# A decoder layer on one core: the attention output projection as split-half products, and a changed order of products

## The chip, the cores and the metric

The kernel runs on one core of a Trainium2 chip. The time is the device time of one execution in microseconds (us). Several executions are taken; one more is profiled, and the profile's rows count from the first instruction of its span.

## What is computed

A decoder layer in fp32 over x of shape (8, 128, 256): three blocks, each followed by a residual and a layer norm. The first is causal self-attention with 16 heads of 16 channels; the last line of it is the projection that the change is about:

```python
Q, K, V = split_heads(Xn @ Wq + bq), split_heads(Xn @ Wk + bk), split_heads(Xn @ Wv + bv)
scores = einsum('bhqd,bhkd->bhqk', Q, K) / sqrt(D_HEAD)      # causal mask
AV = einsum('bhqk,bhkd->bhqd', softmax(scores), V)           # heads joined to (8, 128, 256)
return AV @ Wo + bo                                          # Wo is (256, 256)
x = layernorm(x + attention(x))
x = layernorm(x + long_convolution_block(ctx, ctx, x))
x = layernorm(x + gated_mlp_with_product_key_experts(x))
```

The second block convolves products of context channels with a 256-tap filter for each head, and multiplies by x.

## The kernel before

Everything is held on chip. The batch row b (0 to 7) is the unit of the attention block: 128 tokens on the partitions, 256 channels as KC = 2 chunks of 128. The convolution works on 16 heads h with two chunks c each, `conv(h, c)`, against Toeplitz tiles of the taps, and two heads are done in the step of one batch row, so the convolution of the second block fills TensorE between the pieces of the first.

Each engine has its list of calls written out by hand and runs it strictly in that order; semaphores order the engines among themselves. For b = 1 to 6, TensorE's step (lines 1403 to 1422) is: `values_transpose(b-1)`, `conv(2b,0)`, `project_keys(b+1)`, `project_queries(b+1)`, `max_transpose(b)`, `conv(2b,1)`, `out_project(b-1)`, `scores_t(b)`, `out_project2(b-1)`, `conv(2b+1,0)`, `project_values(b+1)`, `values(b,0)` and `(b,1)`, `conv(2b+1,1)`, `x_transpose(b+2)`, `values(b,2)` and `(b,3)`, `scores(b+1)`. The step of b = 7 and the cross products of the second block are written out behind it (1466 to 1499).

The other engines in a step:

- ScalarE (692 to 712): `conv_out(2b,0)`, `k_cols(b+1)`, `max_rows(b)`, `conv_out(2b,1)`, the copy of `avT` from PSUM, the exponentials `probs(b,0)` and `probs(b,1)` (line 650), `conv_out(2b+1,0)` (line 663), `probs(b,2)`, `probs(b,3)`, the roundings of keys and queries, `conv_out(2b+1,1)`, `values_out(b)` (line 659), `high_queries`, `norm_cols(b+2)`.
- GpSimd (462 to 479): `norm_low(b+1)`, the four causal masks `select(b,r)` on the exponentials (line 448; "mask 2" and "mask 3" are r = 2 and 3), `attn_rstd`, `wrap_products`, `x_bias`, `keys_queries_low(b+1)`.
- VectorE (983 to 1010): four row maxima, `attn_norm(b-1)` (writes `av`), in b = 1, 3 and 5 `skip_weights` (line 953), `q_cols(b+1)` (line 906), `kv_products(b+1,(0,))` (line 896), in b = 1 and 2 the variances of two rows (lines 882 to 960), `attn_res(b-1)` (line 938), `xhat(b+2)`, `kv_products(b+1,(1,))`, `v_rows(b+1)`, `attn_out(b-1)`.

The projection has two parts. `out_project` transposes `av` into PSUM (`avT_ps`), ScalarE copies it to SBUF, and `out_project2` multiplies it in fp32 with Wo, two calls. Its result `wo_ps` lies in the same PSUM bank as `avT_ps` and as the results of `values`; so `values(b,0)` waits until `attn_res(b-1)` has read it. `conv` has one PSUM bank: each waits for the `conv_out` of the one before.

A split product (`split_products`, line 1223) takes two operands as high and low halves in the fp32r type and adds low x high, high x high and high x low. The values projection from b = 2 on and the last block are done like that. The high half is a ScalarE copy into fp32r, the low half a subtraction. The DMA queue is SP's; Wo is its ninth load, before the loop.

Of the kernel before, what the change touches and what calls it, by code (L numbers as in the profile page):

```python
# [7 lines left out]
def decoder_layer(nc, x, ctx_in, wq, wk, wv, wo, taps, w_query, keys, down_embed, up_embed, gate_w, up_w, down_w,  # L8
# [13 lines left out]
    f32r = mybir.dt.float32r  # L22
# [3 lines left out]
    ALU = mybir.AluOpType  # L26
# [3 lines left out]
    P = 128  # L30
    B, S, D = x.shape
# [28 lines left out]
    with es:  # L60
        where = {}

        def sb(name, shape, dt=fp32):
            t = es.enter_context(nc.sbuf_tensor(name, shape, dt))
            where[name] = nc.sbuf_base - int(np.prod(shape[1:])) * (2 if dt == bf16 else 4)
            return t
# [13 lines left out]
        def at(name, home, off, shape, dt=fp32):  # L80
# [52 lines left out]
        nmT = sb("nmT", [P, P], bf16)  # L133
        mask_roll = sb("mask_roll", [P, RG, P], bf16)
        av = sb("av", [P, D])
        avT = sb("avT", [P, KC, P])
        res = sb("res", [P, D])
        negmax = sb("negmax", [P, RG, 32], bf16)
        sel_col = sb("sel_col", [P, KC * 2])
# [116 lines left out]


        names += ("scores_in_psum negmax_zeroed selector_ready max_ready max_in_psum maxT_ready scoresT_in_psum exp_ready probs_ready "
                  "PV_in_psum PV_copied PVq_in_psum av_ready avT_in_psum avT_ready wo_in_psum").split()

        names += "residual2_ready var2_ready rstd2_ready x1_ready".split()

# [105 lines left out]
        def _(pool):  # L368
# [38 lines left out]
            def keys_queries_low(b):  # L407
                if b >= 2:
                    pool.wait_ge(s["scoresT_in_psum"], b - 1)
                i = b % 2  # L410
                low(kT_lo[:, i, :, :], kT[:, i, :, :], kT_hi[:, i, :, :], (s["kT_hi_ready"], b + 1), "kT_lo_ready")
                fl = "p c e t -> p (c e t)"
                low(qT_lo[:, i, :, :, :].rearrange(fl), qT[:, i, :, :, :].rearrange(fl),
                    qT_hi[:, i, :, :, :].rearrange(fl), (s["qT_hi_ready"], b + 1), "qT_lo_ready")
# [47 lines left out]
            for b in range(B - 1):  # L462
                if FIRST_SPLIT <= b + 1:
                    norm_low(b + 1)
                if b >= 2 and 2 * b < B:
                    norm_rstd(b)
                for r in range(RG):
                    select(b, r)
                if b == 0:
                    norm_rstd(1)  # L470
                if b >= 1:
                    attn_rstd(b - 1)
                    wrap_products(b - 1)
                if b == 0:
                    pool.wait_ge(s["loaded_rows"], 16)
                    link(nc.gpsimd.iota(iota_i[:, :], pattern=[[1, NK]], base=0, channel_multiplier=0))
                    nc.gpsimd.tensor_copy(iota_f[:, :], iota_i[:, :]).then_inc(s["consts_ready"], 1)
                x_bias(b)
                keys_queries_low(b + 1)

            def wide_low(i):
                pool.wait_ge(s["weights_hi_ready"], i + 1)
# [112 lines left out]
        def _(act):  # L595
# [44 lines left out]
            def high_queries(b):  # L640
                nc.scalar.copy(qT_hi[:, b % 2, :, :, :].rearrange("p c e t -> p (c e t)"),  # L641
                               qT[:, b % 2, :, :, :].rearrange("p c e t -> p (c e t)")).then_inc(s["qT_hi_ready"], 1)
# [14 lines left out]
            def values_out(b):  # L657
                act.wait_ge(s["PV_in_psum"], RG * (b + 1))
                nc.scalar.copy(pvT, ps[:, 6, :]).then_inc(s["PV_copied"], 1)
# [25 lines left out]
            probs(0, 3)  # L685
            high_keys(1)
            high_queries(1)
            values_out(0)
            norm_cols(2)
            conv_out(1, 1)  # L690
            norm_high(2)
            for b in range(1, B - 1):
                conv_out(2 * b, 0)
                k_cols(b + 1)
                max_rows(b)
                conv_out(2 * b, 1)
                act.wait_ge(s["avT_in_psum"], b)
                nc.scalar.copy(avT[:, :, :], avT_ps).then_inc(s["avT_ready"], 1)
                probs(b, 0)
                probs(b, 1)  # L700
                conv_out(2 * b + 1, 0)
                probs(b, 2)
                probs(b, 3)
                rounded_keys(b + 1)
                rounded_queries(b + 1)
                conv_out(2 * b + 1, 1)
                high_keys(b + 1)
                values_out(b)
                high_queries(b + 1)
                if b + 2 < B:  # L710
                    norm_cols(b + 2)
                    norm_high(b + 2)
# [52 lines left out]
            conv_out(2 * B - 2, 1)  # L765
            max_rows(B - 1)
            act.wait_ge(s["avT_in_psum"], B - 1)
            nc.scalar.copy(avT[:, :, :], avT_ps).then_inc(s["avT_ready"], 1)
            conv_out(2 * B - 1, 0)
            conv_out(2 * B - 1, 1)  # L770
            for r in range(RG):
# [4 lines left out]
            wide_high(0)  # L776
            wide_high(1)
            act.wait_ge(s["avT_in_psum"], B)
            nc.scalar.copy(avT[:, :, :], avT_ps).then_inc(s["avT_ready"], 1)
            cross_query_rows(3)  # L780
            x2_cols(0)
            wide_high(2)
# [84 lines left out]
        def _(dve):  # L867
# [56 lines left out]
            def attn_norm(b):  # L924
# [4 lines left out]
                for t in range(KC):  # L929
# [2 lines left out]
                                    bc(rsum[:, :].rearrange("p (r i) -> p r i", r=RG)[:, :, 2 * t:2 * t + 2], 3, DH),  # L932
                                    ALU.mult).then_inc(s["av_ready"], 1)

            def attn_res(b):
                dve.wait_ge(s["wo_in_psum"], b + 1)
                dve.wait_ge(s["x_bias_ready"], b + 1)
                V.tensor_tensor(res[:, :], wo_ps, xb_sb[:, b, :], ALU.add).then_inc(s["residual2_ready"], 1)
                dve.wait_ge(s["residual2_ready"], b + 1)
                link(V.bn_stats(stat2[:, :], res[:, :]))  # L940
                link(V.bn_aggr(mv2[:, :], stat2[:, :]))
                V.tensor_scalar(var2[:, :], mv2[:, 1:2], EPS, None, ALU.add).then_inc(s["var2_ready"], 1)
# [40 lines left out]
            for b in range(B - 1):  # L983
                for r in range(RG):
                    row_max(b, r)
                if b >= 1:
                    attn_norm(b - 1)
                if b % 2 == 1 and (b + 1) // 2 < TG4:
                    skip_weights((b + 1) // 2)
                q_cols(b + 1)  # L990
                if b == 0:
                    dve.wait_ge(s["loaded_x1"], 16)
                    variances(2, 4)
                if b == 1:
                    dve.wait_ge(s["loaded_ctx1"], 16)
                kv_products(b + 1, (0,))
                if 1 <= b and 2 * b + 2 < B:
                    variances(2 * b + 2, 2 * b + 4)
                if b >= 1:
                    attn_res(b - 1)  # L1000
                    if b + 2 < B:
                        dve.wait_ge(s["rstd1_ready"], (b + 2) // 2 + 1)
                        xhat(b + 2)
                kv_products(b + 1, (1,))
                v_rows(b + 1)
                if b == 0:
                    dve.wait_ge(s["rstd1_ready"], 2)
                    xhat(2)
                else:
                    attn_out(b - 1)  # L1010
# [26 lines left out]
            def cross_out(b):  # L1037
                dve.wait_ge(s["rstd3_ready"], b + 1)
                V.tensor_scalar(x2[:, b, :], res2[:, b % 2, :], mv3[:, 0:1], rstd3[:, :], ALU.subtract, ALU.mult
                                ).then_inc(s["x2_ready"], 1)  # L1040

            for r in range(RG):
                row_max(B - 1, r)
            attn_norm(B - 2)
            cross_products(0, 0)
            attn_res(B - 2)
            cross_products(0, 1)
# [4 lines left out]
            cross_products(2, 0)  # L1052
            attn_norm(B - 1)
            cross_out(0)
            cross_products(2, 1)
            cross_res(1)
            attn_res(B - 1)
# [153 lines left out]
        def _(pe):  # L1211
# [126 lines left out]

            def out_project(b):
                pe.wait_ge(s["av_ready"], KC * (b + 1))  # L1340
                if b == 0:
                    pe.wait_ge(s["loaded_wo"], 16)
                for c in range(KC):
                    last = T(avT_ps[:, c, :], av[:, c * P:(c + 1) * P], ident[:, :])
                last.then_inc(s["avT_in_psum"], 1)

            def out_project2(b):
                pe.wait_ge(s["avT_ready"], b + 1)
                for c in range(KC):
                    last = M(wo_ps, avT[:, c, :], w_sb["o"][:, c, :], start=(c == 0), stop=(c == KC - 1))  # L1350
                last.then_inc(s["wo_in_psum"], 1)

            def conv(h, c):

# [48 lines left out]
            for b in range(1, B - 1):  # L1403
                values_transpose(b - 1)
                conv(2 * b, 0)
                project_keys(b + 1)
                project_queries(b + 1)
                max_transpose(b)
                conv(2 * b, 1)
                out_project(b - 1)  # L1410
                scores_t(b)
                out_project2(b - 1)
                conv(2 * b + 1, 0)
                project_values(b + 1)
                values(b, 0)
                values(b, 1)
                conv(2 * b + 1, 1)
                if b + 2 < B:
                    x_transpose(b + 2)
                values(b, 2)  # L1420
                values(b, 3)
                scores(b + 1)
# [223 lines left out]
```

## Time and profile before

| | |
|---|---|
| executions shown | 249.12, 249.14 and 250.46 us, median 249.14 |
| the profiled execution | 250.62 us, its span 248.9 us |
| mean granted TensorE clock | 0.988 |

A row of the timeline is start and length in us, engine, line, operation, the tile written and those read, partitions x elements and type, and how often it runs; in brackets the idle time of its engine before it and what ended it. L938 is line 938. PE is TensorE, PEld its weight loads, DVE VectorE, ACT ScalarE, POOL GpSimd. A row with x2 merges two instructions that follow each other. fp32 products show as two matmuls for each call.

### The profile page before, as it was taken

What the parts mean: (1) busy time and instruction counts of PE and PEld (TensorE: products, weight loads), DVE (VectorE), ACT (ScalarE), POOL (GpSimd) and SP (SyncE); (2) the same over time, 40 slices, a digit from 0 to 9 for tenths busy, and PEclk for the clock granted to TensorE, in tenths of its full rate; (3) what the DMA queues carried; (4) which work ended last, traced back from release to release, by engine and by line L of the source; (5) the groups of instructions that cost most, each with busy time, mean ns of one, the idle gap of its engine ahead of it and who ended that gap; (6) DMA issues with size and microseconds to landing.
All of it is one profiled execution on the core that took longest, in us unless ns stands there. A gap on an engine that the chain in (4) does not pass through costs nothing.

```text
span 248.9 us, 5616 instructions
## 1 busy us (share of the span) xinstructions
PE 232.9 (94%) x2117; PEld 191.0 (77%) x2117; DVE 189.4 (76%) x474; ACT 125.4 (50%) x297; POOL 142.6 (57%) x213
## 2 busy tenths in 40 slices
PE   7597999999999999999799999999999999999991
PEld 2464777686867675779699978888887889999990
DVE  3486979798789855799779528999999976767654
ACT  2367576858586776545553677433683422111100
POOL 3857476868494959865877891222436663444301
PEclk9999999999999999999989999999999999999997
DMA  6996000000000017430000000000000000000011
GB/s 165 390 350 185 4 3 3 3 3 0 3 3 0 4 38 303 144 111 3 1 0 3 0 4 0 1 0 0 3 1 0 0 3 0 21 24 21 24 40 44
DMA packets 9210, 11.84 MB, mean 48 GB/s; under 512 B 864, under 2 KB 8032, under 8 KB 9184
## 3 DMA queue, kind: packets, MB, share of 16 engines
q1 hardware_dynamic: 8896, 11.21, 13.5%
q10 hardware_dynamic: 288, 0.27, 0.6%
q8 instruction: 17, 0.28, 0.5%
q14 instruction: 9, 0.07, 0.1%
HBM read 10.43 MB, written 1.05 MB: 46 GB/s over the span
## 4 chain that ended last, share of the span: by engine, by line
PE 67%; DVE 11%; POOL 9%; ACT 5%; issue 5%; DMA 1%; POOLq 0%; ACTq 0%; DVEq 0%
PE ps L1226 10%; PE ps L1228 10%; PE ps L1227 10%; PE ps L1366 7%; PE ps L1236 6%; PE ps L1440 5%; PE ps L1329 3%; PE ps L1350 3%; POOL pT L448 2%; PE ps L1313 2%; ACT xnT L606 2%; PE ps L1463 2%; PE ps L1510 1%; PE ps L1572 1%; ACT qT_hi L641 1%
## 5 line engine op out<-in xcount | busy, mean ns | idle before, releaser
L448 POOL TENSOR_SCALAR_AFFINE_SELECT pT<-pT 128x512 f32<-128x512 f32 x32 | 23.7, 765 | 24.9 <-ACT pT L650 24.9
L1366 PE MATMUL ps<-kv,toep 128*128 128x288 f32 x96 | 30.0, 422 | 0.2 <-ACT Y L663 0.2
L573 POOL TENSOR_TENSOR hT_lo<-gs,hT_hi 128x512 fp32r<-128x512 f32 x9 | 12.2, 1355 | 30.3 <-ACT hT_hi L803 30.3
L921 DVE TENSOR_REDUCE negmax<-ps 128x4 bf16<-128x512 f32 x32 | 19.9, 683 | 1.8 <-PE ps L1285 1.8
L663 ACT COPY Y<-ps 128x320 f32<-128x320 f32 x32 | 14.4, 448 | 13.3 <-PE ps L1366 13.2
L650 ACT ACTIVATE pT<-ps 128x512 f32<-128x512 f32 x32 | 17.3, 601 | 4.6 <-PE ps L1313 4.6
L1366 PEld LDWEIGHTS ps<-kv,toep 128*128 128x128 f32 x96 | 16.2, 189 | 4.3 <-issue 1.8
L798 ACT ACTIVATE gs<-ps 128x512 f32<-128x512 f32 x16 | 9.6, 600 | 19.6 <-PE ps L1228 19.6
L568 POOL TENSOR_TENSOR rstd<-var,power 128x1 f32<-128x1 f32 x8 | 4.4, 549 | 25.4 <-DVE var L1180 25.4
L853 ACT CAST cT_hi<-ps 128x512 fp32r<-128x512 f32 x8 | 4.7, 586 | 27.8 <-PE ps L1572 27.8
L1226 PE MATMUL ps<-down_hi,hT_lo 128*128 128x256 f32 x64 | 18.2, 284 | 0.0
L1227 PE MATMUL ps<-down_hi,hT_hi 128*128 128x256 f32 x64 | 18.0, 281 | 0.0
L1228 PE MATMUL ps<-down_lo,hT_hi 128*128 128x256 f32 x64 | 17.9, 279 | 0.0
L1073 DVE TENSOR_TENSOR gs<-ps,gs 128x512 f32<-128x512 f32 x16 | 11.0, 690 | 6.5 <-ACT gs L798 6.3
L1440 PE MATMUL ps<-ident,kk 128*128 128x128 f32 x112 | 14.8, 291 | 0.0
L906 DVE TENSOR_SCALAR qT<-ps,col_sb,head_sel 128x128 f32<-128x128 f32 x32 | 10.9, 402 | 4.7 <-PE ps L1236 4.4
L1440 PEld LDWEIGHTS ps<-ident,kk 128*128 128x128 f32 x112 | 14.3, 208 | 0.1
L896 DVE TENSOR_TENSOR kv<-kk 128x640 f32<-128x640 f32 x14 | 14.0, 1002 | 0.0
L1440 PE MATMUL ps<-ident,kv 128*128 128x128 f32 x112 | 13.4, 276 | 0.1
L1440 PEld LDWEIGHTS ps<-ident,kv 128*128 128x128 f32 x112 | 12.9, 192 | 0.3 <-POOL kv L495 0.3
L1226 PE MATMUL ps<-x2T_hi,gate_lo 128*128 128x512 f32 x32 | 13.0, 407 | 0.0
L1228 PE MATMUL ps<-x2T_lo,gate_hi 128*128 128x512 f32 x32 | 12.7, 397 | 0.0
(218 smaller groups left out, 738.7 us busy)
## 6 DMA issues: line engine op xcount, KB each, us to landing
toep<-in_L_xattn_ssm_kernel SPq DMA_DIRECT2D x4, 512.0 KB, 9.4
kk<-in_ctx SPq DMA_DIRECT2D x1, 1152.0 KB, 9.7
gate_sb<-in_L_ffn_gate_w SPq DMA_DIRECT2D x1, 1024.0 KB, 5.1
up_sb<-in_L_ffn_up_w SPq DMA_DIRECT2D x1, 1024.0 KB, 8.4
down_sb<-in_L_ffn_down_w SPq DMA_DIRECT2D x1, 1024.0 KB, 5.6
out<-y_out SPq DMA_DIRECT2D x8, 128.0 KB, 1.7
x_sb<-in_x SPq DMA_DIRECT2D x1, 768.0 KB, 11.1
deT<-in_L_ffn_down_embed SPq DMA_DIRECT2D x1, 512.0 KB, 7.1
```

Source lines behind the costliest of these rows:

```text
L448: nc.gpsimd.affine_select(out=pT[:, r, :, :, :].rearrange("p t e q -> p (t e) q"), in_=pT[:, r, :, :, :].rearrange("p t e q -> p (t e) q") ...
L573: nc.gpsimd.tensor_tensor(hT_lo[:, m, 512 * g:512 * (g + 1)], gs[:, u % 3, :], hT_hi[:, m, 512 * g:512 * (g + 1)], ALU.subtract).then_inc( ...
L650: nc.scalar.activation(pT[:, r, :, :, :].rearrange("p t e q -> p (t e q)"), sc_ps[:, r, :], ACT.Exp).then_inc(s["exp_ready"], 1)
L663: nc.scalar.copy(Y[:, c, h, :, :, WR:YW].rearrange("p b d i -> p (b d) i"), conv_ps.rearrange("p (b i) -> p b i", i=HD)).then_inc(s["Y_rea ...
L896: V.tensor_tensor(kv[:, b % 2, c, :, :, :, :].rearrange("p h b d i -> p (h b) d i"), view(src, [[KW, 2 * B], [0, ND], [1, HD]]), view(src, ...
L921: V.tensor_reduce(negmax[:, r, 0:KC * 2], sc_ps[:, r, :].rearrange("p (h k) -> p h k", k=P), AX.X, ALU.max, negate=True).then_inc(s["max_r ...
L1226: M(dst, a_lo, b_hi, start=(start and i == 0), stop=False)
L1227: M(dst, a_hi, b_hi, start=False, stop=False)
L1228: last = M(dst, a_hi, b_lo, start=False, stop=(stop and i == len(terms) - 1))
L1236: last = M(dst[:, c, :], w_sb[w][:, k, cs], xnT[:, b % 2, k, :], start=(k == 0), stop=(k == KC - 1))
L1366: last = M(conv_ps.rearrange("p (b n) -> p b n", n=NPR)[:, :, 0:NU], toep[:, h, d * P:(d + 1) * P], kv[:, h // 2 % 2, k, h % 2, :, :, :].r ...
L1440: last = M(ps[:, 4 + b % 2, c * P:(c + 1) * P], z[b % 2][:, c, t, :, :].rearrange("p h j -> p (h j)"), ident[:, :], start=(t == 0), stop=( ...
```

## The change

Wo is split once into `wo_hi` (ScalarE, after `high_queries(1)`) and `wo_lo` (GpSimd, at the end of the step of b = 0). In each step ScalarE's copy writes the high half `avT_hi`, and a new VectorE function `attn_low` subtracts it from `avT_ps` for the low half. `out_project2` waits for that low half and does three products for each chunk, six in all, in place of two fp32 products. The new tiles lie in the space of `x2T_hi`, which is written only after the last projection. In the loop `project_values(b+1)` now comes ahead of `conv(2b+1,0)`.

```diff
+        avT_hi = sb("avT_hi", [P, KC, P], f32r)
+        avT_lo = at("avT_lo", "x2T_hi", 0, [P, KC, P], f32r)
+        wo_hi = at("wo_hi", "x2T_hi", KC * P, [P, KC, D], f32r)
+        wo_lo = at("wo_lo", "x2T_hi", KC * P + KC * D, [P, KC, D], f32r)
...
                 keys_queries_low(b + 1)
+                if b == 0:
+                    low(wo_lo[:, :, :], w_sb["o"][:, :, :], wo_hi[:, :, :], (s["wo_hi_ready"], 1), "wo_lo_ready")
...
             high_queries(1)
+            act.wait_ge(s["loaded_wo"], 16)
+            nc.scalar.copy(wo_hi[:, :, :], w_sb["o"][:, :, :]).then_inc(s["wo_hi_ready"], 1)
             values_out(0)
...
-                nc.scalar.copy(avT[:, :, :], avT_ps).then_inc(s["avT_ready"], 1)
+                nc.scalar.copy(avT_hi[:, :, :], avT_ps).then_inc(s["avT_hi_ready"], 1)
...
+            def attn_low(b):
+                dve.wait_ge(s["avT_hi_ready"], b + 1)
+                V.tensor_tensor(avT_lo[:, :, :], avT_ps, avT_hi[:, :, :], ALU.subtract
+                                ).then_inc(s["avT_lo_ready"], 1)
...
                 q_cols(b + 1)
+                if b >= 1:
+                    attn_low(b - 1)
...
             attn_norm(B - 2)
+            attn_low(B - 2)
             cross_products(0, 0)
...
             cross_out(0)
+            attn_low(B - 1)
             cross_products(2, 1)
...
             def out_project2(b):
-                pe.wait_ge(s["avT_ready"], b + 1)
-                for c in range(KC):
-                    last = M(wo_ps, avT[:, c, :], w_sb["o"][:, c, :], start=(c == 0), stop=(c == KC - 1))
-                last.then_inc(s["wo_in_psum"], 1)
+                pe.wait_ge(s["avT_lo_ready"], b + 1)
+                if b == 0:
+                    pe.wait_ge(s["wo_lo_ready"], 1)
+                split_products(wo_ps, [(avT_hi[:, c, :], avT_lo[:, c, :], wo_hi[:, c, :], wo_lo[:, c, :])
+                                       for c in range(KC)]).then_inc(s["wo_in_psum"], 1)
...
                 out_project2(b - 1)
+                project_values(b + 1)
                 conv(2 * b + 1, 0)
-                project_values(b + 1)
                 values(b, 0)
```

## Rows read from the trace of the kernel before

**Rows 1.** The page: busy time, share of the span and instructions of each engine

```profile
PE 232.9 (94%) x2117; PEld 191.0 (77%) x2117; DVE 189.4 (76%) x474; ACT 125.4 (50%) x297; POOL 142.6 (57%) x213
```

**Rows 2.** The chain that ended last: start, us, what; step b = 4

```profile
61.34 2.05 PE ps L1236 x16
...
65.95 1.06 PE ps L1350 x4
67.01 0.48 PE ps L1366 x2
...
68.21 0.57 PE ps L1329 x16
...
72.77 2.05 PE ps L1236 x16
```

**Rows 3.** Timeline of step b = 4, all engines

```profile
65.01 0.37 ACT L698 COPY avT<-ps 128x256 f32<-128x256 f32 x1
...
67.05 0.42 DVE L938 TENSOR_TENSOR res<-ps,xb_sb 128x256 f32<-128x256 f32 x1 [1.52 <-PE ps L1350]
...
67.53 0.46 ACT L663 COPY Y<-ps 128x320 f32<-128x320 f32 x1 [0.44 <-PE ps L1366]
...
68.54 1.81 POOL L448 TENSOR_SCALAR_AFFINE_SELECT pT<-pT 128x512 f32<-128x512 f32 x2 [0.64 <-ACT pT L650]
68.60 1.26 DVE L896 TENSOR_TENSOR kv<-kk 128x640 f32<-128x640 f32 x1
...
69.99 0.45 ACT L663 COPY Y<-ps 128x320 f32<-128x320 f32 x1 [0.21 <-PE ps L1366]
...
70.41 0.16 PEld L1329 LDWEIGHTS ps<-pT,vext 128*32 128x32 f32 x8 [0.15 <-POOL pT L448]
...
70.90 0.59 ACT L659 COPY pT<-ps 128x512 f32<-128x512 f32 x1 [0.17 <-PE ps L1329]
```

**Rows 4.** Timeline, ScalarE and GpSimd, ahead of the loop and in step b = 1

```profile
23.95 0.59 ACT L659 COPY pT<-ps 128x512 f32<-128x512 f32 x1 [1.30 <-PE ps L1329]
...
32.30 1.24 POOL L448 TENSOR_SCALAR_AFFINE_SELECT pT<-pT 128x512 f32<-128x512 f32 x2 [4.50 <-ACT pT L650]
```

**Rows 5.** Timeline of VectorE, step b = 5

```profile
76.03 1.36 DVE L906 TENSOR_SCALAR qT<-ps,col_sb,head_sel 128x128 f32<-128x128 f32 x4
77.31 0.81 DVE L896 TENSOR_TENSOR kv<-kk 128x640 f32<-128x640 f32 x1
```

**Rows 6.** Timeline of GpSimd and VectorE, step b = 6

```profile
89.54 1.23 POOL L448 TENSOR_SCALAR_AFFINE_SELECT pT<-pT 128x512 f32<-128x512 f32 x2 [2.94 <-ACT pT L650]
...
91.12 0.82 DVE L896 TENSOR_TENSOR kv<-kk 128x640 f32<-128x640 f32 x1
...
91.40 1.62 POOL L448 TENSOR_SCALAR_AFFINE_SELECT pT<-pT 128x512 f32<-128x512 f32 x2 [0.62 <-ACT pT L650]
```

**Rows 7.** Timeline of VectorE and ScalarE, step b = 1

```profile
30.34 0.81 DVE L896 TENSOR_TENSOR kv<-kk 128x640 f32<-128x640 f32 x1
30.64 0.38 ACT L698 COPY avT<-ps 128x256 f32<-128x256 f32 x1
...
32.68 0.42 DVE L938 TENSOR_TENSOR res<-ps,xb_sb 128x256 f32<-128x256 f32 x1 [0.23 <-PE ps L1350]
```

**Rows 8.** Timeline behind the loop, all engines

```profile
111.49 0.81 DVE L1023 TENSOR_TENSOR kk<-Y,ps 128x640 f32<-128x640 f32 x1
111.56 0.37 ACT L779 COPY avT<-ps 128x256 f32<-128x256 f32 x1 [2.42 <-PE ps L1344]
...
118.44 0.45 POOL L495 TENSOR_TENSOR kv<-kv 128x128 f32<-128x128 f32 x1 [0.68 <-DVE kv L1026]
118.86 2.50 POOL L484 TENSOR_TENSOR gate_lo<-gate_sb,gate_hi 128x512 fp32r<-128x512 f32 x2
...
122.70 0.41 PE L1453 MATMUL ps<-ident,xb_sb 128*128 128x128 f32 x2 [1.71 <-ACT x2T_hi L734]
```

**Rows 9.** Busy time of each engine (and instructions), granted clock, DMA share, GB/s of one stretch

```profile
123.00:127.00 4.00, 3.95 (x22) 3.87 (x21) 3.90 (x10) 3.59 (x13) 3.44 (x6) 0.57 0.00 0
```

More of the change, by code:

```diff
@@ L135, in decoder_layer @@
         av = sb("av", [P, D])
-        avT = sb("avT", [P, KC, P])
+        avT_hi = sb("avT_hi", [P, KC, P], f32r)
+        avT_lo = at("avT_lo", "x2T_hi", 0, [P, KC, P], f32r)
+        wo_hi = at("wo_hi", "x2T_hi", KC * P, [P, KC, D], f32r)
+        wo_lo = at("wo_lo", "x2T_hi", KC * P + KC * D, [P, KC, D], f32r)
         res = sb("res", [P, D])
@@ L258, in decoder_layer @@
         names += ("scores_in_psum negmax_zeroed selector_ready max_ready max_in_psum maxT_ready scoresT_in_psum exp_ready probs_ready "
-                  "PV_in_psum PV_copied PVq_in_psum av_ready avT_in_psum avT_ready wo_in_psum").split()
+                  "PV_in_psum PV_copied PVq_in_psum av_ready avT_in_psum avT_hi_ready avT_lo_ready wo_hi_ready wo_lo_ready wo_in_psum").split()
         names += "residual2_ready var2_ready rstd2_ready x1_ready".split()
@@ L767, in _ @@
             act.wait_ge(s["avT_in_psum"], B - 1)
-            nc.scalar.copy(avT[:, :, :], avT_ps).then_inc(s["avT_ready"], 1)
+            nc.scalar.copy(avT_hi[:, :, :], avT_ps).then_inc(s["avT_hi_ready"], 1)
             conv_out(2 * B - 1, 0)
@@ L778, in _ @@
             act.wait_ge(s["avT_in_psum"], B)
-            nc.scalar.copy(avT[:, :, :], avT_ps).then_inc(s["avT_ready"], 1)
+            nc.scalar.copy(avT_hi[:, :, :], avT_ps).then_inc(s["avT_hi_ready"], 1)
             cross_query_rows(3)
@@ L1340, in out_project @@
                 pe.wait_ge(s["av_ready"], KC * (b + 1))
-                if b == 0:
-                    pe.wait_ge(s["loaded_wo"], 16)
                 for c in range(KC):
```

## The prediction

> **What bounds the kernel now.** I read the page's busy times first: TensorE is busy for 94% of the span, the other engines for 50 to 76% [rows 1]. Then the chain of waits: through the batch loop it stays on TensorE, and one step of the loop takes 72.77 - 61.34 = 11.43 us [rows 2]. In it the old projection stands with 1.06 us, the convolution after it with 0.48, and the six split products of the values projection fill the gap from 67.49 to 68.21, 0.72 us [rows 2]. So far this looks like a kernel in which any TensorE time saved is won.
>
> The timeline of the same step shows that it isn't. After `conv(2b+1,0)` ends at 67.49, ScalarE, which had waited 0.44 us for it, copies it out, runs exponentials 2 and 3, and GpSimd, which had waited 0.64 us for exponential 2, masks the two (`select`). TensorE waits 0.15 us for the second mask before `values(b,3)`; ScalarE waits 0.17 us for that before `values_out` [rows 3]. Behind it come the roundings and `norm_cols`, for which the next step's key projection waits. This second chain starts at the very convolution that the change moves. Its slack is thin: ScalarE idles 0.21 + 0.17 = 0.38 us between that copy and `values_out` (67.53 to 70.90, so 2.99 us of work) [rows 3], and the mask chain has none.
>
> **The change part by part.** *Preparing Wo.* One 128x512 ScalarE rounding stands ahead of `values_out(0)`, where ScalarE idles 1.30 us, and one 128x512 GpSimd subtraction ahead of a 4.50 us idle stretch [rows 4]. ScalarE's 128x512 copy of `values_out` takes 0.59 us [rows 3], two GpSimd subtractions of that size 2.50, so 1.25 each [rows 8]; both fit, so I take 0. Without that cover it is 0.59 + 1.25 = 1.84 us, once. No row shows when Wo lands; if it is late, the same 1.30 us is used up first.
>
> *The products.* Two fp32 products (1.06 us) become six fp32r products of the shape and form that the values projection runs in 0.72 us [rows 2]. The saving is 1.06 - 0.72 = 0.34 us per batch, 2.7 us for eight. Bounds: 0, if the six behind a wait took as long as the two, and 0.34, as these six run without a gap.
>
> *The low half.* `attn_low` is a VectorE subtraction of one PSUM and one SBUF operand, 128x256: `res` has just these operands and takes 0.42 us [rows 3]. Bounds: 0.37 us, ScalarE's copy of the tile [rows 3], and 0.82, the 128x640 product [rows 6]. It waits for `avT_hi`, and VectorE runs in order, so `kv_products(b+1,0)`, the variances and `attn_res` queue behind it. In even steps (b = 4, 6) the copy ends at 65.38, the subtraction at about 65.85, and TensorE comes to the projection at 65.95 [rows 2, 3]: no stall. In b = 3 and 5 `skip_weights` makes `q_cols` last until 77.39, when TensorE is already there (65.95 + 11.43 = 77.38) and the copy done (65.38 + 11.43 = 76.81) [rows 5]. The low half takes the place of the product at 77.31 [rows 5] and ends at 77.73; with 0.04 us to TensorE that is 77.77: 0.39 us of stall. That outweighs the 0.34 saved.
>
> *The swapped order.* The values projection now stands ahead of the convolution, so the convolution ends 0.72 - 0.34 = 0.38 us later in an even step and 0.39 + 0.38 = 0.77 later in an odd one. All of the second chain moves with it.
>
> Even step b = 4: ScalarE reaches `values_out` at 67.53 + 0.38 + 2.99 = 70.90, where it started before. For the masks one thing changes. In the old order `kv_products(b+1,1)` issues 0.06 us after mask 2 starts (68.60 and 68.54); the pair of masks takes 1.81 us, the product 1.26 [rows 3]. In b = 6 the product takes 0.82 us, and the pair ends at 93.02, 1.08 us after it [rows 6]. So the second mask waits for the product. Now `res` comes 0.34 us earlier, the product runs from 68.26 to 69.08, ahead of mask 2 (released at 68.54 + 0.38 = 68.92), and the pair ends near 69.08 + 1.08 = 70.16 instead of 70.35. The step is then ScalarE's: 0. In b = 6 the product is over before the pair, which alone takes 1.23 us, and GpSimd's masks and what follows set the end: 91.40 + 0.38 + 1.23 = 93.01 against 93.02 [rows 6], -0.01. An even step wins nothing.
>
> The Trainium skill ("SBUF — State Buffer", "Who interferes with whom") says that VectorE with two SBUF inputs and GpSimd reading SBUF exclude each other for a whole instruction; the pair's 1.08 us after the product agrees. Were they only to share, b = 1 and 2 below would cost nothing and the sum would give 250.5; by the rule it stands.
>
> Odd steps: in b = 3 ScalarE's 0.38 us of idle time is used up and `values_out` comes 0.77 - 0.38 = 0.39 late. In b = 5 VectorE is 0.2 us ahead, since the masks of b = 4, and with them `values`, `scores` and the row maxima, ended 0.2 earlier: +0.19.
>
> Steps b = 1 and 2 also have the variances in front of `res`. The product of b = 1 started at 30.34; now it follows the low half, which the copy lets start at about 31.06 and end at 31.48, so it starts near 31.42, 1.08 later (rows overlap by some 0.08 us, as in rows 5); `res` waited 0.23 us and so comes 0.85 us late, and `kv_products(b+1,1)`, 1.55 us behind `res`, at 35.08 [rows 7]. Mask 2, which stood near 34.25 (68.54 less three steps), is released 0.38 later and runs until about 35.2, so the product waits behind it: it goes between the masks as before, the pair keeps its 1.81 us, and `values(b,3)` comes 0.38 late. If mask 3 goes first it is 0. b = 2 has the same pieces. Two steps: +0.76 (0 to 0.76).
>
> *The end of the loop.* `attn_low(6)` falls where VectorE idles. `attn_low(7)` doesn't: VectorE would start `cross_products(2,1)` at 111.49, but `avT` ends at 111.93 [rows 8]. So it waits to 111.97, works to 112.39, and the product starts at 112.31: +0.82 (0.34, the work alone, if the copy came earlier). VectorE is the chain from 105 to 118; at its end GpSimd waits 0.68 us for it [rows 8], then two subtractions, a ScalarE rounding and `x2_cols(1)` follow, for which TensorE waits 1.71 us [rows 8]. All of it lands on the path.
>
> **Sum.** 0 - 0.01 + 0.39 + 0.19 + 0.76 + 0.82 = +2.15 us, with the 8 x 0.34 of saved TensorE time already used up in it. The profiled execution took 250.62 us, 1.72 more than its span, so it would take 252.8. The runs shown have a median of 249.14 (249.12, 249.14, 250.46), so the profiled one is like the longest. After the 1.71 us of idle TensorE, its granted clock drops to the lower level, 1.2 GHz, between 123 and 127 us: it is 0.57 of full speed on the mean, which loses 4 x 0.43 = 1.7 us of TensorE work [rows 9]. That is about the 1.3 to 1.5 us between the long and the short executions, so I take the median to be without it: 249.14 + 2.15 = 251.3 us.
>
> **Rivals.** *TensorE alone decides.* If the later convolution is absorbed, the eight savings come through: 249.14 - 2.7 = 246.4 us. For it: 94% busy, the chain on TensorE. Against it: the 0.15 and 0.17 us waits of rows 3, which leave no room. It decides from the point where ScalarE and GpSimd could take the convolution 0.38 us later without moving `values(b,3)`. Chance 0.15.
>
> *The product stays between the masks in every step.* If `res` isn't earlier, the two even steps lose 0.38 each, and the odd ones 0.77 each instead of 0.39 and 0.19: 0.38 + 0.39 + 0.38 + 0.58 = 1.73 more, so 253.0 us. For it: the present order is 0.06 us from either case. Against: `res` waited 1.52 us for the projection in even steps [rows 3]. Chance 0.15.
>
> *The clock drops in every run.* The idle stretch ahead of it grows by up to 0.8 us; with the drop in the median 251.3 + 1.4 = 252.7 us. For it: it fell after 1.71 us. Against: two of the runs shown seem to be without it. Chance 0.15.
>
> *Only the tail is lost.* Mask 3 wins the port in b = 1 and 2, and in b = 3 and 5 VectorE arrives early enough not to stall TensorE (0.39 us, `q_cols` being all that stands ahead): 249.14 + 0.82 = 250.0. For it: TensorE's idle time in b = 4 was as small as 0.15 us. Against: [rows 5]. Chance 0.2.
>
> **Numbers.** My forecast keeps 0.35, with a range of its own of 250.3 to 252.3 (0.8 less to 1.0 more: b = 1 and 2 at 0, or the even steps not winning the masks back). The range of 8 in 10 reaches from 247.0, just above the first rival, to 253.2, just above the second. About 1% is what a measurement of this kernel can tell from no change, so 246.65 and 251.63 are the marks: faster 0.13 (most of the first rival), slower 0.40 (the second and third, and a third of the forecast's own case), within 0.47.
>
> **What would show it.** Right: in the profile after, a step of the loop near 11.4 us in b = 4 and near 11.8 in b = 1, 2, 3; VectorE waiting about 0.4 us ahead of `attn_low(7)`; TensorE waiting for `attn_low` in b = 3 and 5; ScalarE waiting longer for `conv(2b+1,0)`; mask 2 behind the product in b = 4. Wrong: a step of 11.1 us or less, or TensorE waiting less at `values(b,3)` while the convolution still comes later. A first `res` or `values` delayed by Wo's halves would show a cost that I took as nothing.

## The result and the profile after

| | before | after |
|---|---|---|
| median | 249.13 us | 253.54 us |
| executions | 249.11, 249.12, 249.14, 250.46 us | 252.06, 253.45, 253.63, 253.70 us |
| profiled execution, its span | 250.62 us, 248.9 us | 253.70 us, 252.0 us |
| mean granted TensorE clock of it | 0.988 | 0.988 |

The time after is 1.0153 times that before, with a 95% interval of 1.011 to 1.0196: the change makes the kernel slower, by about 1.5%. The executions of either kernel lie at two levels some 1.4 us apart, one with and one without a fall of TensorE's granted clock behind its idle stretch near the end. Like against like that is +2.94 us (252.06 to 249.12) and +3.08 us (the two profiled executions).

The first line of the page after, which answers to [rows 1]:

```profile
PE 233.6 (93%) x2133; PEld 190.3 (76%) x2133; DVE 192.9 (77%) x482; ACT 124.9 (50%) x298; POOL 142.9 (57%) x214
```

TensorE is no less busy than before, although two full-precision products gave way to six cheaper ones in each batch. The chain of waits of step b = 4 after, beside [rows 2] (start, us, what):

```profile
62.52 2.05 PE ps L1252 x16
...
66.38 0.77 PE ps L1329 x23
67.14 0.33 PE ps L1242
67.47 0.12 PE ps L1243
...
68.64 0.12 PE ps L1244
68.76 0.48 PE ps L1381 x2
69.25 0.57 PE ps L1345 x16
```

The first split product behind the score products takes 0.33 us in the chain, each of the other eleven 0.12. All twelve take 68.76 - 67.14 = 1.62 us, where the projection (1.06) and the values projection (0.72) took 1.78. So the projection saves 0.14 to 0.16 us, not 0.34.

The timeline of step b = 4 after, all engines, beside [rows 3]:

```profile
66.19 0.38 ACT L705 CAST avT_hi<-ps 128x256 fp32r<-128x256 f32 x1
...
66.60 0.42 DVE L944 TENSOR_TENSOR avT_lo<-ps,avT_hi 128x256 fp32r<-128x256 f32 x1 [0.62 <-ACT avT_hi L705]
...
67.08 0.39 PE L1242 MATMUL ps<-wo_hi,avT_lo 128*128 128x256 f32 x1
...
69.29 0.45 ACT L668 COPY Y<-ps 128x320 f32<-128x320 f32 x1 [1.01 <-PE ps L1381]
...
69.64 0.82 DVE L903 TENSOR_TENSOR kv<-kk 128x640 f32<-128x640 f32 x1
...
70.29 1.25 POOL L451 TENSOR_SCALAR_AFFINE_SELECT pT<-pT 128x512 f32<-128x512 f32 x2 [1.21 <-ACT pT L655]
...
72.09 0.59 ACT L664 COPY pT<-ps 128x512 f32<-128x512 f32 x1
...
73.95 0.38 PE L1252 MATMUL ps<-xnT,w_k 128*128 128x128 f32 x1
```

`avT_lo` is ready in time. The copy of the convolution waits 1.01 us for TensorE, where it waited 0.44 before: the convolution ends 0.57 us later. From that copy to `values_out` it is now 72.09 - 69.29 = 2.80 us without a wait, before 70.90 - 67.53 = 3.37 [rows 3]. So ScalarE's slack was 0.57 us, and just that is used up: the step takes 73.95 - 62.52 = 11.43 us, as before.

The same views, step by step, give a table of lengths in us. A step runs from its first key projection to the next; "b = 6" runs from there to the first product of the fusion with the cross queries (`kv<-Y`), "end" from that to the last GpSimd term of batch 3 (118.44 in [rows 8]):

| kernel | b=1 | b=2 | b=3 | b=4 | b=5 | b=6 | end |
|---|---|---|---|---|---|---|---|
| before | 11.32 | 11.52 | 11.43 | 11.43 | 11.43 | 21.25 | 12.99 |
| after | 11.49 | 11.59 | 12.14 | 11.43 | 12.27 | 21.43 | 13.83 |
| difference | +0.17 | +0.07 | +0.71 | 0.00 | +0.84 | +0.18 | +0.84 |

These are 2.81 us of the 3.1 us by which the span grew. Of the rest, 0.23 us lies ahead of step 1 (27.07 and 27.30), and isn't the change's: 0.22 of it is there at the very first key projection (8.25 and 8.47), and the step of b = 0, in which Wo is split, takes 12.08 us in both.

Steps b = 3 and 5 after, TensorE, ScalarE, VectorE and GpSimd in the timeline:

```profile
54.05 0.37 ACT L705 CAST avT_hi<-ps 128x256 fp32r<-128x256 f32 x1
...
55.18 0.41 DVE L944 TENSOR_TENSOR avT_lo<-ps,avT_hi 128x256 fp32r<-128x256 f32 x1
...
55.64 0.39 PE L1242 MATMUL ps<-wo_hi,avT_lo 128*128 128x256 f32 x1 [0.64 <-DVE avT_lo L944]
...
57.85 0.45 ACT L668 COPY Y<-ps 128x320 f32<-128x320 f32 x1 [1.72 <-PE ps L1381]
...
78.99 0.39 PE L1242 MATMUL ps<-wo_hi,avT_lo 128*128 128x256 f32 x1 [0.41 <-DVE avT_lo L944]
...
81.19 0.45 ACT L668 COPY Y<-ps 128x320 f32<-128x320 f32 x1 [1.48 <-PE ps L1381]
...
81.58 0.41 DVE L895 TENSOR_SCALAR xh<-x_sb,mv,rstd 128x256 f32<-128x256 f32 x1 [0.29 <-issue]
...
81.91 0.82 DVE L903 TENSOR_TENSOR kv<-kk 128x640 f32<-128x640 f32 x1
82.20 1.61 POOL L451 TENSOR_SCALAR_AFFINE_SELECT pT<-pT 128x512 f32<-128x512 f32 x2 [1.45 <-ACT pT L655]
...
84.36 0.59 ACT L664 COPY pT<-ps 128x512 f32<-128x512 f32 x1 [0.29 <-PE ps L1345]
```

In b = 3 the convolution's copy waits 1.72 - 0.44 = 1.28 us longer than in [rows 3]; less the slack of 0.57 that is 0.71, the whole of that step's loss. In b = 5 it is 1.04, so 0.47; the other 0.37 us is that `values_out` comes 84.36 - 81.19 = 3.17 us behind the copy instead of 2.80, since VectorE stands still for 0.29 us, its product reaches into mask 2, and the pair of masks takes 1.61 us.

Behind the loop (VectorE, ScalarE, GpSimd and TensorE after, beside [rows 8]):

```profile
113.76 0.37 ACT L786 CAST avT_hi<-ps 128x256 fp32r<-128x256 f32 x1 [2.42 <-PE ps L1358]
...
114.17 0.42 DVE L944 TENSOR_TENSOR avT_lo<-ps,avT_hi 128x256 fp32r<-128x256 f32 x1 [0.40 <-ACT avT_hi L786]
...
114.51 0.81 DVE L1037 TENSOR_TENSOR kk<-Y,ps 128x640 f32<-128x640 f32 x1
...
121.48 0.46 POOL L500 TENSOR_TENSOR kv<-kv 128x128 f32<-128x128 f32 x1 [0.68 <-DVE kv L1040]
...
125.73 0.41 PE L1468 MATMUL ps<-ident,xb_sb 128*128 128x128 f32 x2 [1.70 <-ACT x2T_hi L741]
```

VectorE waits 0.40 us for the last high half and works 0.42; the last term on GpSimd follows 13.83 us after the stretch began. TensorE then idles as long as before, 1.70 us, and in the 4 us that answer to [rows 9] the granted clock is the same 0.57:

```profile
126.00:130.00 4.00, 3.95 (x21) 3.85 (x20) 3.90 (x10) 3.59 (x13) 3.44 (x6) 0.57 0.00 0
```

### The profile page after: what moved, and what is told of

Its sections match the earlier page's. It is cut to its first block, busy times and chain, and to the rows that moved or that the text cites. A ratio compares the mean times of both kernels' runs of the same rounds, so it can differ in the third digit from the quotient of the medians.

```text
span 252.0 us, 5658 instructions
## 1 busy us (share of the span) xinstructions
PE 233.6 (93%) x2133; PEld 190.3 (76%) x2133; DVE 192.9 (77%) x482; ACT 124.9 (50%) x298; POOL 142.9 (57%) x214
## 4 chain that ended last, share of the span: by engine, by line
PE 64%; DVE 17%; POOL 7%; ACT 6%; issue 5%; POOLq 0%; ACTq 0%; DVEq 0%
PE ps L1242 11%; PE ps L1243 11%; PE ps L1244 11%; PE ps L1455 7%; PE ps L1381 4%; PE ps L1252 4%; DVE negmax L928 3%; POOL pT L451 3%; PE ps L1389 2%; DVE toep L965 2%; DVE qT L913 2%; PE ps L1345 2%; PE ps L1478 2%; PE ps L1329 2%; ACT xnT L611 2%
## 5 line engine op out<-in xcount | busy, mean ns | idle before, releaser
L451 POOL TENSOR_SCALAR_AFFINE_SELECT pT<-pT 128x512 f32<-128x512 f32 x32 | 21.6, 698 | 26.5 <-ACT pT L655 26.5
L1345 PE MATMUL ps<-pT,vext 128*32 128x128 f32 x256 | 11.3, 281 | 1.8 <-POOL pT L451 0.9
```

The costliest lines, as they stand in the source:

```text
L451: nc.gpsimd.affine_select(out=pT[:, r, :, :, :].rearrange("p t e q -> p (t e) q"), in_=pT[:, r, :, :, :].rearrange("p t e q -> p (t e) q") ...
L1345: last = M(ps[32 * i:32 * i + 32, 6, r * P:(r + 1) * P], vext[:, b % 2, h, :], pT[:, r, t, e, :], start=True, stop=True)
```

## The experiments

The theory after the comparison (A): the order costs 0.57 us of lateness in each step, which the slack just covers; VectorE, late in b = 3 and 5 because of `skip_weights`, stalls TensorE and goes past the slack; `attn_low(7)` lengthens the end. The rival (B): the projection itself, with its extra dependence on ScalarE and VectorE, costs what it gains, wherever it stands. In the first four runs the kernel before took 249.31 us, in the last four 249.30.

**The old order with the new products** (`e1_conv_first`, from the kernel after):

```diff
-                project_values(b + 1)
                 conv(2 * b + 1, 0)
+                project_values(b + 1)
```

> The changed kernel with the old order: the convolution ahead of the values projection, all else as changed. Theory A (three separate prices: the swapped order uses up ScalarE's idle time, the late low half stalls TensorE in b = 3 and 5, and the last low half sits on VectorE's chain): the convolution ends 0.72 us earlier in every step, the stalls of 0.64 and 0.41 us in b = 3 and 5 then fit in ScalarE's idle time, all steps of the loop return to 11.3 to 11.5 us, and only the 0.84 us behind the loop are left: span near 250.0 us instead of 252.0. Rival B (the low half itself, its VectorE time and its wait, is the price in the loop, whatever the order): b = 3 and 5 stay above 11.9 us, span 251.5 or more.

Measured: 250.33 us, ratio 1.0039 (1.0016 to 1.0062). The steps from b = 1 are 11.49, 11.67, 11.44, 11.29 and 11.65 us, the end 13.83. The even step b = 4 now gains the 0.14 us that the projection saves. In b = 5 TensorE still waits 0.41 us for the low half. That this stall would fit in ScalarE's idle time was a miss: the step pays for it, and +0.22 is the stall less the saving, within 0.05. In b = 3 the stall is short, since `skip_weights` is: the first weight load waits 0.29 us for the low half, but its product starts only 0.09 us behind the last score product (54.95 and 54.86). That eats the saving, so the step takes 11.44 us, before's length. Timeline of VectorE and TensorE, steps 3 and 5:

```profile
52.16 1.13 DVE L965 SCALAR_TENSOR_TENSOR toep<-anti,row_sb,toep 128x128 f32<-128x128 f32 x4
...
78.00 0.38 PE L1242 MATMUL ps<-wo_hi,avT_lo 128*128 128x256 f32 x1 [0.41 <-DVE avT_lo L944]
```

The same four in b = 3 of the kernel after:

```profile
52.37 1.61 DVE L965 SCALAR_TENSOR_TENSOR toep<-anti,row_sb,toep 128x128 f32<-128x128 f32 x4
```

They take 1.61 us there, beside two GpSimd subtractions, of `qT` until 52.56 and of `xnT` from 52.52 to 53.31; in e1 both are over by 52.03, ahead of them. So (A) holds for the order, and (B) falls: where the low half is in time, the new projection is cheaper. A late low half costs in either order.

**The order alone** (`e2_order_only`, from the kernel before, with its full-precision products):

```diff
-                conv(2 * b + 1, 0)
                 project_values(b + 1)
+                conv(2 * b + 1, 0)
```

> The kernel before with the swapped order alone, the projection still two fp32 products. Theory A: the convolution ends 0.72 us later in each step, against about 0.57 us of idle time on ScalarE, so each of six steps loses 0.15 us and the last one, where GpSimd's masks lead on, 0.5 or more: span 250.0 to 250.3 instead of 248.9. Rival B: the order costs nothing by itself (span 248.9). Rival C: the order is most of the 3 us (span above 251).

Measured: 250.97 us, ratio 1.0047 (1.002 to 1.0074); b = 3, 4 and 5 take 11.57, 11.58 and 11.58, b = 6 21.57 (+0.32, where 0.5 or more was expected), the end 13.00. The timeline of b = 4:

```profile
68.69 0.46 ACT L663 COPY Y<-ps 128x320 f32<-128x320 f32 x1 [1.16 <-PE ps L1366]
...
71.50 0.59 ACT L659 COPY pT<-ps 128x512 f32<-128x512 f32 x1
```

The copy waits 1.16 - 0.44 = 0.72 us longer, just the values projection; 0.72 - 0.57 = 0.15, which is what each step loses. The slack has been measured twice. Up to the end of b = 6 the order alone costs 79.42 - 78.38 = 1.04 us, the new products alone (e1) 0.27, both together 1.97: 0.66 us more than the sum. By steps that is 0.56 and 0.47 more in b = 3 and 5, and 0.15 and 0.21 less in b = 1 and 2. In b = 3 it is the stall of 0.64 us, which in e1 is nearly gone; in b = 5 mostly the 0.37 us after VectorE's pause, which in e1 delays nothing, as its masks go ahead of the product.

**The last low half behind the product it delays** (`e3_low_late`, from after):

```diff
-            attn_low(B - 1)
             cross_products(2, 1)
+            attn_low(B - 1)
```

> The changed kernel with the last low half moved on VectorE's list from ahead of the second half of the cross products of row 2 to behind it. Theory A: VectorE no longer waits 0.40 us and no longer works 0.42 us on its chain ahead of that product, but the low half's own 0.34 us stays in the chain ahead of the next one; of the 0.84 us lost behind the loop 0.4 to 0.8 come back: span 251.2 to 251.6. Rival: what follows the last projection (its residual and norm) then comes late instead, and nothing is won: span 252.0.

Measured: 251.49 us, ratio 1.0077 (1.0043 to 1.0111). Steps b = 1 to 6 are those of the kernel after within 0.01 us, and the end takes 13.34 instead of 13.83: the wait is gone, and the work remains (timeline behind the loop):

```profile
114.32 0.54 DVE L1040 TENSOR_TENSOR kk<-Y,ps 128x384 f32<-128x384 f32 x1
114.78 0.41 DVE L944 TENSOR_TENSOR avT_lo<-ps,avT_hi 128x256 fp32r<-128x256 f32 x1
...
125.14 0.41 PE L1468 MATMUL ps<-ident,xb_sb 128*128 128x128 f32 x2 [1.33 <-ACT x2T_hi L741]
```

TensorE's idle stretch shrinks to 1.33 us, and no execution of this kernel shows the fall of the clock (251.46 to 251.76).

**The convolution's weights out of the way** (`e4_skip_late`, from after):

```diff
-                if b % 2 == 1 and (b + 1) // 2 < TG4:
-                    skip_weights((b + 1) // 2)
                 q_cols(b + 1)
...
                 v_rows(b + 1)
+                if b % 2 == 1 and (b + 1) // 2 < TG4:
+                    skip_weights((b + 1) // 2)
```

> The changed kernel with the skip weights of b = 1, 3 and 5 moved on VectorE's list from ahead of the query columns to behind the value rows, where VectorE idles 1.3 us; the order of products stays swapped. Theory A: the low half is ready when TensorE comes for it, its waits of 0.64 and 0.41 us go, b = 3 and 5 fall from 12.14 and 12.27 to 11.4 to 11.6 us, span 250.6. Rival C (the order is the price): the two steps stay near 12 us.

Measured: 251.91 us, ratio 1.0107 (1.0061 to 1.0153). b = 3 falls from 12.14 to 11.49 and b = 5 from 12.27 to 11.48; in both, VectorE now waits 0.62 us for ScalarE's high half, TensorE doesn't wait for the low half, and the 0.29 us pause of b = 5 is gone (timeline of b = 5):

```profile
77.85 0.42 DVE L944 TENSOR_TENSOR avT_lo<-ps,avT_hi 128x256 fp32r<-128x256 f32 x1 [0.62 <-ACT avT_hi L705]
...
78.33 0.38 PE L1242 MATMUL ps<-wo_hi,avT_lo 128*128 128x256 f32 x1
```

So `skip_weights` is what made the low half late. In b = 1, where VectorE has no idle time in which to put it, the move costs 0.31 us more, and in b = 2 0.12.

**All causes out at once** (`e5_low_in_time`, from after): e1's order, e3's place of `attn_low(B - 1)`, and

```diff
-                if b % 2 == 1 and (b + 1) // 2 < TG4:
-                    skip_weights((b + 1) // 2)
+                if b == 1:
+                    skip_weights(1)
...
-                if 1 <= b and 2 * b + 2 < B:
-                    variances(2 * b + 2, 2 * b + 4)
...
                 v_rows(b + 1)
+                if b in (0, 2):
+                    variances(4 + b, 6 + b)
+                if b in (3, 5):
+                    skip_weights((b + 1) // 2)
```

> The six split products stay, the convolution part is back ahead of the values projection, attn_low(7) stands behind cross_products(2,1), skip_weights of steps 3 and 5 stand behind the copy of the value rows, and the variances of later batches stand in steps 0 and 2, so that VectorE reaches each attn_low when ScalarE has its high half ready. Theory: the loss was the order (0.57 us late per step against 0.57 us of slack at best) and VectorE's lateness in two steps; with both gone the 0.16 us that a projection saves shows in each of five steps, so the loop from 27.1 to the first kv<-Y product is 78.4 - 5 x 0.16 = about 77.6 us, the stretch from there to the batch-3 tree 13.3 us against 13.0, and the kernel 0.3 to 0.6 us faster than before's 249.1 (248.5 to 248.8). Rival: the split products themselves are worth nothing in a step because another engine sets it; then the loop is 78.4 us or more and the time 249.4 or more.

Measured: 248.58 us, ratio 0.9943 (0.992 to 0.9965): faster than both kernels. Like against like, without the fall of the clock, it is 0.6 us (248.58 to the 249.1 of the lower level); the ratio shows more because a part of before's executions have the fall. The steps take 11.17, 11.28, 11.30, 11.28 and 11.28 us, b = 6 21.12, the end 13.33. Every step gains the saving of its projection, 0.13 to 0.15 us (0.24 in b = 2), and no execution shows the fall of the clock. The chain of waits of b = 4 prices the projection by itself:

```profile
64.73 0.77 PE ps L1331 x22
65.49 0.33 PE ps L1244
65.82 0.12 PE ps L1245
...
66.29 0.12 PE ps L1246
66.41 0.48 PE ps L1383 x2
66.89 0.12 PE ps L1244
...
67.61 0.57 PE ps L1347 x16
```

The six take 66.41 - 65.49 = 0.92 us, against 1.06 for the two before. The values projection, six of the same form behind the convolution, takes 67.61 - 66.89 = 0.72.

**The last projection in full precision** (`e6_fp32_last`, as e5 but for what follows; ScalarE copies the last `avT` in full precision, to `avT_full`):

```diff
+                if b == B - 1:
+                    pe.wait_ge(s["avT_hi_ready"], B)
+                    for c in range(KC):
+                        last = M(wo_ps, avT_full[:, c, :], w_sb["o"][:, c, :], start=(c == 0), stop=(c == KC - 1))
+                    last.then_inc(s["wo_in_psum"], 1)
+                    return
...
-            attn_low(B - 1)
```

> As e5_low_in_time, but the last batch's projection stays two full-precision products and has no attn_low. Theory: the stretch behind the loop is then before's 13.0 us again, where TensorE had time to spare and VectorE none; loop about 77.6 us as in e5; the kernel 0.7 to 0.9 us faster than before where the clock stays up (248.3), and 0.3 us less than e5 in its stretch. The 1.7 us idle stretch of TensorE ahead of the third x2 transposition is back, and with it the clock's fall in a part of the executions (249.8 there). Rival: the stretch does not come back to 13.0 us, so that something other than attn_low(7) lengthened it.

Measured: 248.15 us, ratio 0.9929 (0.9902 to 0.9956), the fastest of all; like against like it is 1.0 us. The end is 13.01 us, before's, and the steps are e5's within 0.01 us. The expectation that the clock falls in some executions was not met: the idle stretch is back, and all six lie at 247.96 to 248.19. At before's rate of falls, six without one can be chance. TensorE's row behind the loop:

```profile
121.75 0.41 PE L1476 MATMUL ps<-ident,xb_sb 128*128 128x128 f32 x2 [1.71 <-ACT x2T_hi L742]
```

**Only the VectorE work moved** (`e8_values_alone_moved`, from the kernel before, the control for e5 and e6: the variances in steps 0 and 2, nothing of the change).

> The kernel before with only the variances of batches 4 to 7 moved to steps 0 and 2, nothing of the change: the control for e5 and e6. Theory: no change, 249.1 and 250.5, steps of 11.43 us, since TensorE's chain sets them. Rival: what e5 gains comes from the moved VectorE work alone; then this kernel is as much faster as e5.

Measured: 249.85 us, ratio 1.0005 (0.9981 to 1.003). Steps of 11.33, 11.51, 11.42, 11.43 and 11.42 us, before's within 0.01: what e5 gains doesn't come from the moved variances. The `skip_weights` of b = 3 and 5, which e5 moves too, were not moved here; that move alone was not tried, but before's b = 4, which has none, takes the same 11.43 us. The variances matter only with the low half in front of them: in b = 1 and 2 e1, whose variances stand where after's do, takes 11.49 and 11.67 us, e5 11.17 and 11.28.

**TensorE's idle stretch filled** (`e9_before_filled`, from the kernel before; the products' result is not used):

```diff
                 cross_sum(b, 1)
+                if b == 3:
+                    pe.wait_ge(s["var3_ready"], 3)
+                    for _ in range(6):
+                        M(ps[:, 4, :], ones_bf[:, :], bc(ones_bf[:, :], 1, 4), start=True, stop=True)
                 x2_transpose(b - 1)
```

> The kernel before with six 512-column bf16 products of ones into a bank whose sums have been read, in TensorE's 1.7 us idle stretch ahead of the third x2 transposition; their result is not used. Theory: the two levels of before's times (249.1 and 250.5) are the clock falling behind that idle stretch in some executions and not in others; filled, it does not fall, and all executions lie at 249.1 to 249.4. Rival: the two levels have another cause; then a third of the executions are at 250.5 still, with a granted clock near 0.99.

Measured: 249.19 us, all twelve executions between 248.92 and 249.56, while 17 of the 46 of the kernel before that ran beside these experiments are above 250.3. TensorE's rows, then the same 4 us as in [rows 9]:

```profile
120.79 1.46 PE L1501 MATMUL ps<-ones_bf 128*128 128x512 bf16 x6
122.66 0.41 PE L1453 MATMUL ps<-ident,xb_sb 128*128 128x128 f32 x2 [0.42 <-ACT x2T_hi L734]
```

```profile
123.00:127.00 4.00, 3.95 (x36) 3.91 (x36) 3.90 (x11) 3.56 (x12) 3.44 (x6) 1.00 0.00 0
```

The clock stays at its upper level, 2.4 GHz, and TensorE runs 36 instructions in these 4 us instead of 22. One row doesn't prove it, since the profiled execution of e8 keeps the clock up in these 4 us too (1.00, 35 instructions) behind an unfilled 1.71 us; the twelve executions do. So the upper of the two levels of before's times is the clock's fall behind this idle stretch.

## Why the prediction was right and wrong

The forecast was 251.3 us, +2.15. The median is 253.54, 0.34 us above the range; by the ratio, 1.0153 x 249.13 = 252.9, it is inside. "Within 1%" had the largest chance, 0.47, and what came was slower by over 1%, which had 0.40. By the steps:

| term | forecast | measured |
|---|---|---|
| Wo's halves | 0 | 0 on the path |
| b = 1, b = 2 | +0.38 each | +0.17, +0.07 |
| b = 3 | +0.39 | +0.71 |
| b = 4 | 0 | 0.00 |
| b = 5 | +0.19 | +0.84 |
| b = 6 | -0.01 | +0.18 |
| the end | +0.82 | +0.84 |
| sum | +2.15 | +2.81 |

That the sums are this near is partly luck: b = 1 and 2 were put 0.52 us too dear, b = 3, 5 and 6 together 1.16 us too cheap.

**Right: what bounds the step, and what the order costs.** That a second chain starts at the convolution, and that a TensorE saving behind which the convolution comes later buys nothing, is shown by b = 4 (0.00), by e2 (the order alone loses) and by e1 (in b = 4 and 6 the old order gives the 0.14 back). The rival "TensorE alone decides" fell with that: no step of the kernel after is shorter than before's. The rival with the product between the masks in every step fell too: the second pair of masks takes 1.25 us in b = 4, where it took 1.81.

**Right: the end.** 0.82 us were forecast for `attn_low(7)`, 0.34 of it the work and the rest the wait. e3 takes the wait away and leaves 13.34 - 12.99 = 0.35; e6 takes both away and leaves 13.01.

**Wrong: the saving.** The step that failed is "1.06 - 0.72 = 0.34 us per batch". The 0.72 was read from products that follow the convolution; behind the score products (32*128 in their rows, where these are 128*128) the first one takes 0.33 instead of 0.12. The old projection paid the same: followed one by one in the chain of waits, its four instructions of b = 4 take 0.41, 0.22, 0.21 and 0.22 us. So 1.06 held these 0.2 us and 0.72 didn't. The six take 0.92, and the saving is 0.14. For the convolution, that is 0.19 us more lateness than forecast: 0.57 instead of 0.38. In b = 6, which the masks end, it is the whole difference: 91.40 + 0.57 + 1.23 = 93.20 in the place of 93.01, so +0.18 instead of -0.01.

**Wrong: the slack, and the two errors cancel in b = 4.** "ScalarE idles 0.21 + 0.17 = 0.38 us" counted the waits of two rows. When they close, the next row also starts before the one ahead has ended, by 0.12 us at the second copy (71.40, the rounding ends at 71.52) and 0.08 at `values_out` (72.09, 72.17), and the copy-to-`values_out` stretch shrank by 0.57. With 0.57 late and 0.57 slack the even step comes out at 0, by the forecast's route though not by its sizes.

**Wrong: b = 3 and b = 5.** The stall was seen, with its cause (e4), but put at 0.39 us where b = 3 shows 0.64: `skip_weights` took 1.61 us there instead of before's 1.47, and started 0.09 later in its step. In b = 5, "VectorE is 0.2 us ahead" failed: with the convolution 0.57 late the masks of b = 4 ended no earlier than before (70.29 + 1.25 - 62.52 = 9.02 us into the step, 68.54 + 1.81 - 61.34 = 9.01 before), so there was no lead. That gives 0.47; the other 0.37 goes with VectorE's 0.29 us pause ahead of `xhat`, which the forecast didn't have and whose cause is open.

**Wrong: b = 1 and 2.** There the forecast took the masks to stay split around the product. They went together, ahead of it (timeline of b = 1 after):

```profile
34.25 0.65 PE L1345 MATMUL ps<-pT,vext 128*32 128x128 f32 x16 [0.32 <-DVE res L950]
...
34.90 0.84 DVE L895 TENSOR_SCALAR xh<-x_sb,mv,rstd 128x256 f32<-128x256 f32 x1
34.97 1.27 POOL L451 TENSOR_SCALAR_AFFINE_SELECT pT<-pT 128x512 f32<-128x512 f32 x2 [1.21 <-ACT pT L655]
35.67 1.25 DVE L903 TENSOR_TENSOR kv<-kk 128x640 f32<-128x640 f32 x1
```

The pair takes 1.27 us, the "0" that the text named as the other branch. The forecast had the product at 35.08, which is 35.31 in this run, as its step starts 0.23 us later; it came at 35.67, since `xhat`, now beside mask 2, took 0.84 us instead of before's 0.41. What is left, 0.17 and 0.07, goes with a wait that it didn't name: TensorE's first `values` products now wait 0.32 us for `res`, which the low half and the variances delay. e5, with the variances elsewhere, has no loss in these steps.

The rule cited from the Trainium skill ("SBUF — State Buffer", "Who interferes with whom"), that VectorE with two SBUF inputs and GpSimd reading SBUF exclude each other, was borne out: in b = 5 both pairs of masks end 1.08 us after a product that was running when they started (79.66 and 80.74; 82.73 and 83.81), the forecast's own figure, and take 1.45 and 1.61 us instead of the 1.23 of a pair alone; and in b = 1 the product that starts under the masks takes 1.25 us instead of 0.82.

**The clock.** That the two levels of the times are the clock's fall is shown by e9. The forecast put the median on the level without it, as before's median is; of the four executions after, three have the fall. This is 1.4 us of the distance between forecast and median. It had been priced as a rival (252.7), but not for a reason that came true: the idle stretch did not grow (1.70 us). Three of four against before's 17 of 46 can be chance, so whether the change makes the fall more frequent is not shown.

## What to carry to other kernels

Before a reordering is priced, find the other chain that starts at the moved product, and take its slack from the stretch's length with all waits closed, not from the waits that the rows show. Price a short run of products where it will stand, with its first product, not by a run of the same shape elsewhere. Where a cheaper form needs one more operation of an in-order engine, ask whether that engine is free at that moment: here, with VectorE's other work moved aside, the split form in seven of eight batches makes the kernel 1.0 us (0.4%) faster than before (e6, like against like), and in the eighth full precision is the cheaper.

## What was not expected of the hardware

GpSimd's subtractions lengthened VectorE's work beside them by most of the time that they shared. GpSimd and VectorE after, in b = 1:

```profile
27.31 1.27 POOL L408 TENSOR_TENSOR wo_lo<-w_o,wo_hi 128x512 fp32r<-128x512 f32 x1
27.64 2.36 DVE L965 SCALAR_TENSOR_TENSOR toep<-anti,row_sb,toep 128x128 f32<-128x128 f32 x4
```

These four took 1.33 us before (at 27.42), with 0.38 us of GpSimd's subtraction of `xnT` beside them. Now they run beside 0.94 us of the `wo_lo` subtraction and all 0.78 us of that of `xnT`, and take 1.03 us more for 1.34 us more of shared time. The profile shows no wait of TensorE from it.

The pause of 0.29 us ahead of `xhat`, for which the profile names no releaser ("issue"), stands in b = 5 of the kernel after (81.58), of e1 (80.59) and of e3 (81.47), and not in e4. A late low half behind `skip_weights` is not enough for it: b = 3 of the kernel after has both and no pause (`xhat` at 57.88, right behind the row ahead). VectorE's list is the same in the three kernels up to there, and another one in e4. In the DMA view a packet of 8 KB of an instruction queue follows the start of this `xhat` by 0.65 to 0.86 us in the three, and by 1.2 us in e4 and before. Whether the pause has to do with that remains open; it wasn't tried by itself.

An idle stretch of one length need not have one outcome: behind 1.70 or 1.71 us TensorE's clock fell in 17 of 46 executions of the kernel before, 3 of 4 of the kernel after, 6 of 12 of e8, 5 of 10 of e2, 2 of 4 of e4, 1 of 10 of e1 and none of 6 of e6; behind 1.33 us (e3) and 1.34 us (e5) it fell in none of five and nine, and behind 0.42 us (e9) in none of twelve. What besides the length decides was not tried.
